# A graph layer on one core: edge attributes for the selectors come from PSUM, two selector products in place of three, other load and tail orders

## The diff under test

ScalarE copies the attributes of an iteration into free columns of two PSUM banks, behind the MLP weights, and `select` reads them there; one selector covers 8 tiles, the other 6 (before: 4, 4 and 6). SyncE loads the edges of an iteration as soon as the hidden product of the one before has read the buffer, between the index loads, and the attributes earlier; ScalarE issues the load of the output tile's channels ahead of its copy of the sums. Behind the loop, VectorE's Newton steps come first, the two adds stand back to back, four warm-up products of TensorE are gone, and its second transposition comes ahead of the last output's first term.

```diff
-PARTS = [(0, FIRST[2]), (FIRST[2], HALF), (HALF, SLOTS)]
+PARTS = [(0, HALF), (HALF, SLOTS)]
...
+    BEHIND = 2 * W_COLS
+    attr_ps = [banks[i][:, BEHIND:BEHIND + n * COMP] for i, n in ((0, HALF), (2, SLOTS - HALF))]
...
+                def edges_of_next(it, half, pair):
+                    sp.wait_ge(s_hid_mm, it * 2 + (half + 1))
+                    load_edges(half, pair)
...
+                for half in range(len(HALVES)):
+                    edges_of_next(1, half, after)
                 with sp.Fori(0, iterations(sp)):
...
-                    for half in range(len(HALVES)):
-                        sp.wait_ge(s_hid_mm, it * 2 + (half + 1))
-                        load_edges(half, following)
                     for q in range(len(INDEX_COLS)):
                         sp.wait_ge(s_prod, it * NG + 2 * (q + 1))
                         load_index(q, following)
-                        if q == 1:
-
-                            sp.wait_ge(s_sel, it * SELECTORS)
+                        if q == 0:
+
+                            sp.wait_ge(s_attr_ps, it * 2)
                             sp.dma_start(attr[:, :], attr_d[:, bass.ds(following * PAIR_ATTR, PAIR_ATTR)])\
                               .then_inc(s_attr, 16)
+                        if q in (1, 2):
+                            edges_of_next(it + 1, q - 1, after)
...
+            def lay_attributes(it, half):
+
+                act.wait_ge(s_attr, it * 16 + 16)
+                act.wait_ge(s_prod, it * NG + 5 + 2 * half)
+                a = half * HALF * COMP
+                nc.scalar.activation(attr_ps[half], attr[:, a:a + attr_ps[half].shape[1]], ACT.Copy)\
+                  .then_inc(s_attr_ps, 1)
...
+                    load_channels(it, tile)
                     stage_sums(it, tile)
                     load_rows(it, tile)
                     silu(it + 1, 1, False)
                     gate_of(it)
+                    lay_attributes(it + 1, 0)
+                    lay_attributes(it + 1, 1)
                     copy_sums(it, 0, NG - 1)
...
-            def select(it, part):
-
-                a, b = PARTS[part]
+            def select(it, half):
+
+                a, b = PARTS[half]
...
-                dve.wait_ge(s_attr, it * 16 + 16)
-
-                dve.wait_ge(s_agg, it * NG + (2, 4, 8)[part])
-                e = attr[:, a * COMP:b * COMP].rearrange("p (j k n) -> p j k n", k=COMP, n=1)\
-                    .to_broadcast([P, b - a, COMP, WINDOW])
+
+                dve.wait_ge(s_w, it * NG + 2 * (half + 1))
+
+                dve.wait_ge(s_agg, it * NG + 4 * (half + 1))
+                e = attr_ps[half].rearrange("p (j k n) -> p j k n", k=COMP, n=1).to_broadcast([P, b - a, COMP, WINDOW])
...
                     select(it, 0)
                     multiply(it, 0)
-                    select(it, 1)
                     multiply(it, 1)
                     add_sums(it, 0, at_node(0))
                     multiply(it, 2)
                     move_window(v, 0, j)
-                    select(it, 2)
+                    select(it, 1)
                     multiply(it, 3)
...
-                add_sums(it + 1, 1, at_node(1), last_turned_ps, 0)
-                end_rows(0)
-                add_sums(it + 1, 0, at_node(0), turned_ps, 1)
-                end_statistics(0)
                 for k in range(NEWTON_OPS):
                     link(newton_step(k, P, moments, half_var, newton, rstd))
+
+                add_sums(it + 1, 1, at_node(1), last_turned_ps, 0)
+                add_sums(it + 1, 0, at_node(0), turned_ps, 1)
                 nc.vector.tensor_scalar(summed[:, :], summed[:, :], moments[:, 0:1], rstd[:, :], ALU.subtract, ALU.mult)\
                   .then_inc(s_prev_norm, 1)
+                end_rows(0)
+                end_statistics(0)
                 end_rows(1)
...
+                if q < 2:
+
+                    pe.wait_ge(s_attr_ps, it * 2 + (q + 1))
...
-                for _ in range(WARM_UP // 2):
-                    nc.tensor.matmul(end_out_ps[1][:, 0:P], ones[:, :], ones[:, :], start=True, stop=True)
...
                 turn(it + 1, 1, last_b=True)
+                turn(it + 1, 0, behind=True)
                 output(end_out_ps[1], [xa_of(LIMIT)])
-                turn(it + 1, 0, behind=True)
```

More of the change, by code:

```diff
@@ L242, in build @@
     iota_ps = banks[0][:, 512 - WINDOW:512]
-    assert 2 * W_COLS <= 512 - WINDOW
+    BEHIND = 2 * W_COLS
+    attr_ps = [banks[i][:, BEHIND:BEHIND + n * COMP] for i, n in ((0, HALF), (2, SLOTS - HALF))]
+    assert BEHIND + HALF * COMP <= 512 - WINDOW
     turned_ps = banks[6]
@@ L266, in build @@
     s_attr = sem("attr_loaded")
+    s_attr_ps = sem("attributes_in_psum")
     s_ones = sem("ones_made")
@@ L407, in _ @@
                     sp.register("sync_pass") as pass_reg, sp.register("sync_step") as step_reg, \
-                    sp.register("sync_tile") as tile_reg, sp.register("stored") as stored_reg:
+                    sp.register("sync_tile") as tile_reg, sp.register("next_tile") as next_tile_reg, \
+                    sp.register("index_pair") as index_reg, sp.register("stored") as stored_reg, \
+                    sp.register("loaded") as loaded_reg:
                 sp.reg_mov(reg, 1)
@@ L412, in _, with to_next_pass @@
                 sp.reg_mov(pass_reg, 0)
+                def to_next_pass():
+                    v, j = pair_of(sp, pair_reg), pass_of(sp, pass_reg)
+                    sp.reg_mov(tile_reg, next_tile_reg)
+                    tile_of(sp, next_tile_reg, first_tile_of(sp, v), j)
+                    advance(sp, pair_reg, pass_reg, step_reg, v, j)
+                def edges_of_next(it, half, pair):
+                    sp.wait_ge(s_hid_mm, it * 2 + (half + 1))
+                    load_edges(half, pair)
+                sp.reg_mov(next_tile_reg, 0)
+                to_next_pass()
+                after = pair_of(sp, pair_reg)
+                for half in range(len(HALVES)):
+                    edges_of_next(1, half, after)
                 with sp.Fori(0, iterations(sp)):
                     it = sp.snap(reg, min_val=1, max_val=pairs * max_passes)
[L415 to L418, removed]
-                    for half in range(len(HALVES)):
-                        sp.wait_ge(s_hid_mm, it * 2 + (half + 1))
-                        load_edges(half, following)
+                    sp.reg_mov(index_reg, pair_reg)
+                    following = pair_of(sp, index_reg)
+                    to_next_pass()
+                    after = pair_of(sp, pair_reg)
                     for q in range(len(INDEX_COLS)):
@@ L434, in _ @@
                 sp.reg_mul(stored_reg, reg, 16)
+                sp.reg_add(loaded_reg, stored_reg, 16)
                 stored = sp.snap(stored_reg, min_val=16, max_val=16 * (pairs * max_passes + 1))
+                loaded = sp.snap(loaded_reg, min_val=32, max_val=16 * (pairs * max_passes + 2))
                 previous = sp.snap(tile_reg, min_val=0, max_val=LIMIT - 1)
@@ L439, in _ @@
                 sp.dma_start(out_d[bass.ds(previous * P, P), :], summed[:, :]).then_inc(s_prev_out, 16)
+                for half in range(len(HALVES)):
+                    sp.wait_ge(s_edges[half], loaded)
             sp.wait_ge(s_end_norm[1], 1)
@@ L539, in silu @@
                   .then_inc(s_hid, 1)
+            def lay_attributes(it, half):
[4 more added lines that the diff above has]
+                  .then_inc(s_attr_ps, 1)
+            for half in (0, 1):
+                lay_attributes(0, half)
             silu(0, 0, True)
@@ L572, in stage_sums, with load_channels, load_rows @@
                 last.then_inc(s_staged, 1)
-            def load_rows(it, tile):
+            def load_channels(it, tile):
                 act.wait_ge(s_fin, it + 1)
                 act.dma_start(xa_t[:, :], xa_d[:, bass.ds(tile * P, P)]).then_inc(s_xa_rows, 16)
+            def load_rows(it, tile):
                 act.wait_ge(s_yv, it + 1)
@@ L1073, in sum_group @@
                     return
-                if g in (0, 2, 4):
-                    pe.wait_ge(s_sel, it * SELECTORS + (1 + g // 2))
+                if g % 4 == 0:
+                    pe.wait_ge(s_sel, it * SELECTORS + (1 + g // 4))
                 if g < 2:
```

## What the kernel has to compute

```python
h_s, h_v = lin1(x) * a                       # a table of 3125 x 160 rows
hid = silu(edge_scalars @ fc_w1 / 8)         # 103125 x 64
w1, w2, w3, w4, w5 = split(hid @ fc_w2 / 8)  # 64, 64, 32, 32, 32 per edge
es, ev = h_s[edge_src], h_v[edge_src]        # a gather per edge
e0, e1 = edge_attr[:, :1], edge_attr[:, 1:4]
mid_s = concat(w1 * es * e0, w4 * einsum('eci,ei->ec', ev, e1) / 3)
mid_v = concat((w2 * es) * e1, w3 * ev * e0, w5 * cross(ev, e1) / 2)
agg = segment_sum(mid, edge_dst) / 4
out = layernorm(x + gate(lin_sc(x) * a + lin2(agg) * a))
```

## The kernel as it stood

| | before |
|---|---|
| median of 3 runs | 1062.59 us (1061.94 to 1064.09) |
| profiled execution, its own time | 1059.92 us |
| its span in the profile | 1058.1 us |
| PE busy | 913.0 us (86%) |
| DVE busy | 774.4 us (73%) |
| POOL busy | 784.3 us (74%) |
| ACT busy | 418.0 us (40%) |
| granted TensorE clock, mean | 0.971 |
| DMA | 114.23 MB, mean 108 GB/s |

### Profiler output for the unedited kernel

One profiled execution on the slowest core, in us unless ns is written; L12 is line 12 of the kernel. 1 busy time (PEld: TensorE's weight loads), 2 busy tenths in 40 slices (PEclk: granted clock), 3 DMA queues, 4 the chain that ended last, 5 costly groups with the idle time before them and its releaser, 6 DMA issues.

```text
span 1058.1 us, 36828 instructions
## 1 busy us (share of the span) xinstructions
PE 913.0 (86%) x10544; PEld 606.7 (57%) x10544; DVE 774.4 (73%) x2320; ACT 418.0 (40%) x1195; POOL 784.3 (74%) x827
## 2 busy tenths in 40 slices
PE   8888989889888888888888889888888898889887
PEld 7555656555556555555565556555555565555555
DVE  6677777777777777777777777777777777777776
ACT  5334343434343434343434343434343434343433
POOL 5777777777777777777777777777777777777773
PEclk9899998999999999999999999999999989999999
DMA  8344443434343434344434343434443433443441
GB/s 247 105 102 110 103 111 101 110 102 110 102 110 102 110 102 110 102 110 102 110 102 110 102 110 102 110 102 110 103 109 103 109 103 109 103 110 103 110 103 40
DMA packets 127349, 114.23 MB, mean 108 GB/s; under 512 B 59714, under 2 KB 105996, under 8 KB 127340
## 3 DMA queue, kind: packets, MB, share of 16 engines
q0 software_dynamic: 38688, 66.08, 24.2%
q1 hardware_dynamic: 60204, 31.91, 11.4%
q10 hardware_dynamic: 28448, 16.13, 5.1%
HBM read 107.12 MB, written 6.92 MB: 108 GB/s over the span
## 4 chain that ended last, share of the span: by engine, by line
POOL 30%; issue 27%; DMA 17%; DVE 12%; PE 7%; DVEq 4%; POOLq 1%; SPq 0%; ACTq 0%; ACT 0%
POOL arena L483 30%; DMA arena<-h_table,index 14%; DVE arena L790 6%; DVE arena L781 3%; PE bank L1086 2%; DMA xa_t<-xa_dram 2%; PE bank L1122 2%; DVEq L329 1%; PE bank L1060 1%; DVEq L348 1%; DVE newton L874 1%; DVEq L776 1%; DVEq L906 1%; DVE rel L934 0%; PE bank L1034 0%
## 5 line engine op out<-in xcount | busy, mean ns | idle before, releaser
L483 POOL DMA_INDIRECT arena<-h_table,index x806 | 771.4, 957 | 256.7 <-issue 222.9
L1086 PE MATMUL bank<-arena,selector 128*32 128x192 f32 (+2 forms) x6448 | 360.9, 331 | 27.5 <-DVE arena L790 25.7
L790 DVE TENSOR_TENSOR arena<-bank,arena 128x288 f32<-128x288 f32 x806 | 332.3, 448 | 0.0
L781 DVE TENSOR_TENSOR arena<-bank,arena 128x256 f32<-128x256 f32 x461 | 179.9, 390 | 184.5 <-DMA arena<-h_table,index 170.3
L1086 PEld LDWEIGHTS bank<-arena,selector 128*32 128x32 f32 x6448 | 235.5, 110 | 88.7 <-DVE arena L790 56.8
L1060 PE MATMUL bank<-weights,hidden 64*128 64x224 f32 x1614 | 228.9, 397 | 0.2 <-DVE arena L790 0.2
L1060 PEld LDWEIGHTS bank<-weights,hidden 64*128 64x128 f32 x1614 | 143.9, 196 | 116.4 <-issue 111.0
L1047 PE MATMUL bank<-edges,weights 128*128 128x512 f32 x232 | 128.2, 637 | 69.9 <-DMA edges<-edges_dram 67.3
L818 DVE TENSOR_TENSOR selector<-arena,attr 128x512 f32<-128x512 f32 x174 | 135.4, 778 | 13.6 <-PE bank L1086 8.6
L538 ACT ACTIVATE hidden<-bank 128x512 f32<-128x512 f32 x116 | 63.1, 544 | 154.2 <-PE bank L1047 152.0
L569 ACT ACTIVATE acc_t<-acc_k 128x512 f32 x57 | 35.9, 630 | 167.0 <-DVE acc_c L839 163.9
(11 more groups left out here) (109 smaller groups left out, 532.6 us busy)
## 6 DMA issues: line engine op xcount, KB each, us to landing
edges<-edges_dram SPq DMA_DIRECT2D x58, 256.0 KB, 2.7
arena<-h_table,index POOLq DMA_INDIRECT x806
edges<-edges_dram SPq DMA_DIRECT2D x58, 192.0 KB
rows_in<-rows_dram ACTq DMA_DIRECT2D x57, 80.5 KB
out_dram<-normed ACTq DMA_DIRECT2D x57, 80.0 KB
xa_t<-xa_dram ACTq DMA_DIRECT2D x57, 64.0 KB
index<-src_dram SPq DMA_DIRECT2D x174, 2.0 KB
attr<-attr_dram SPq DMA_DIRECT2D x58, 28.0 KB
```

Of the source, the lines that this page charges most:

```text
L483: pool.indirect_dma_start(out=gathered[:, j, :], out_offset=None, in_=table, in_offset=bass.IndirectOffsetOnAxis(ap=index[g // 2][:, col:c ...
L781: nc.vector.tensor_tensor(products[:, g, 0:n, AT_ES:].rearrange("p t (a c) -> p t a c", a=2)[:, :, :, 0:S_CH], wv[:, :, 0:2 * S_CH].rearra ...
L790: last = nc.vector.tensor_tensor(bass.AP(arena, products_at + (2 * g + k) * PROD, [[ARENA, P], [KIND_STEP, 3], [V_CH, 3], [1, V_CH]]), kin ...
L1086: last = nc.tensor.matmul(sums_ps[ab][c * WINDOW:(c + 1) * WINDOW, to:to + count * length], selector[:, j * P + c * WINDOW:j * P + (c + 1) ...
```

## On the chip

Change in run time: -1.2%.

| | before | after |
|---|---|---|
| median of 4 runs | 1062.49 us (1061.94 to 1064.09) | 1050.34 us (1049.14 to 1051.88) |
| profiled execution, its own time | 1059.92 us | 1051.88 us |
| its span | 1058.1 us | 1050.1 us |
| granted TensorE clock, mean | 0.971 | 0.993 |

The ratio is 0.9884, 95% interval 0.9869 to 0.9898: the change makes the kernel 12.15 us faster. The two profiled executions are only 8.0 us apart: the one of before is faster than all of its timed ones, the one of after is the slowest of its own.

The account below looks back on a forecast made before the run. The prediction took GpSimd's queue of 806 back-to-back gathers to bound the kernel. From 1062.6 us it took 8.5 us of gather stretch and 1.3 us at the end, giving 1052.8 us, 8 times in 10 between 1049.5 and 1058.0.

Parts of the forecast that it names:

- What bounds the loop: GpSimd's 806 gathers, issued back to back, bound the loop: 14 per iteration at 0.94 + 0.30 us, 17.4 us.
- The gathers' stretch: In the loop, gathers starting inside a selector product lose time; of about 9.7 us lost, 8.5 us should go.
- the one undisturbed gather: In the profile before, a gather overlapping VectorE's products with an operand in PSUM took 0.94 us.
- VectorE's time: In the loop, VectorE has slack, as it waits for gathers and edges; no size of its own given.
- the forecast's way to a slower kernel: In the loop, one-hot and selector in SBUF suffice to hold GpSimd: 0.15 us more per iteration, about 1070 us; slower: 0.05.
- ScalarE's copies: In the loop, two small copies fall into ScalarE's idle time, behind the gate and ahead of the sums' copies.
- The end: Behind the loop, adds back to back and earlier Newton steps give about 1 us, dropped warm-up products up to 0.5 us.
- The sum: For the whole kernel, 1062.6 - 8.5 - 1.3 = 1052.8 us, 8 times in 10 between 1049.5 and 1058.0.

## Looking back

### Why the prediction was right

The main cause of the measured outcome: VectorE's selector products, which read both their operands from SBUF, held up gathers that GpSimd started while they ran (9.3 us over 106 of them), and GpSimd's row of gathers is what sets the length of the loop. With the attributes in PSUM the hold-up is gone (0.2 us over 56). The number that shows it: the changed kernel with nothing altered but the memory of the attributes' copy, SBUF instead of PSUM, took 1058.2 us, and 1050.3 us as changed; the mean of a gather was 955 against 946 ns.

- **What bounds the loop.** The forecast said that GpSimd's 806 gathers, one issued behind the other, do, and that the others have slack. Right. The idle time before the gathers is 256.7 us before and 258.3 us after, nearly all of it the fixed 0.30 us. With the edges and the channels loaded as late as before, TensorE lost 54.4 and 18.2 us waiting and 20.6 us of busy time, and the kernel took 1050.0 us, against 1050.3 us with the early loads.
- **The gathers' stretch.** The forecast read 9.7 us of stretch from the mean of 957 ns and expected 8.5 us of it to go. It was 8.9 us by the busy time (771.4 to 762.5 us), 8.8 us from the first gather's start to the last one's. Nearly all of it was the selector products' doing: 106 gathers that started inside one lost 9.3 us, in the changed kernel 56 lost 0.2 us. The forecast's evidence was thin, as the one undisturbed gather that it showed started ahead of the product and not inside it; that its conclusion holds is shown by at least 248 gathers of the same trace that start inside products with an operand in PSUM and take at most 0.96 us, one of them with 0.66 us to come (0.94 us). The size rests in part on the old kernel's timing: nearly all of its gathers met only the last 0.40 us of a selector product. That the memory of this one operand decides it is shown by the two runs that change little else: to PSUM in the old kernel, 0.2 us of stretch over 96 gathers that start in a selector product, and back to SBUF in the new one, 7.8 us over 66. By which path the product and the gather meet, no trace shows.
- **VectorE's time.** Two selector products of 8 and 6 tiles took 126.2 us in place of 135.4 us for three, 9.2 us less of an engine that has slack, as the forecast said. Products twice as long held nobody up with one operand in PSUM: the forecast's way to a slower kernel (1070 us) needed the one-hot and the selector in SBUF to be enough to hold a gather up; they are not, as a gather that started with 0.99 us of such a product to come took 0.94 us.
- **ScalarE's copies.** They cost 22.9 us of ScalarE and fell into its idle time, as forecast; the change without early edges, merged products and the new end, with these copies in it, took 1051.1 us.
- **The end.** The forecast was 1.0 us for the adds and Newton steps and up to 0.5 us for the dropped warm-up products, 1.3 us in the sum. From VectorE's product of the fifth group to the last store it was 12.35 us before and 11.03 us after, 1.3 us less; TensorE's wait for the second add fell from 1.10 to 0.25 us. The whole kernel with the old order put back took 1052.6 us, 2.2 us more. The part that goes beyond 1.3 us lies, in that trace, ahead of VectorE's product of the fifth group, and no run separates it, nor the warm-up products from the rest. Nor does the 2.2 us add to the rest: with the attributes' memory alone changed the kernel took 1051.1 us, so that the new end, the merged products and the early loads together are worth only 0.8 us on top of it. Whether the merged products cost some of what the new end gives is open, as no run changed them alone.
- **The sum.** Forecast 9.8 us, measured 12.15 us (1062.5 to 1050.3). The term that was too small can't be named for certain. With the attributes' memory alone changed, the kernel was 10.9 us faster than before, where the forecast gave that term 8.5 us; with that memory alone changed back, the new kernel lost 7.9 us. The forecast's rows came from one execution, and that one, at 1059.92 us, was faster than all timed ones of before (1060.24 to 1064.09 us over both sets); from profile to profile the change is 8.0 us, and 9.5 us with the first gather's start set equal, since in the changed kernel's profile it came 1.5 us late (26.84 against 25.36 us). Three variants of the changed kernel had it at 24.79, 24.91 and 25.07 us, so the change does not by itself make it late. The remaining 2.6 us, between the profiled execution of before (1059.92 us) and its median (1062.49 us), stay open; that the gathers are stretched more in other executions would fit, but no trace shows it.

### What to carry to other kernels

Where GpSimd issues indirect DMAs back to back, compare the duration of one with its undisturbed value and look at what VectorE runs when a stretched one starts; a product with both operands in SBUF is the suspect. Here the copy of its small broadcast operand to PSUM, by an engine with idle time, removed the hold-up (9.3 us of stretch before, 0.2 us after). Earlier loads that end large waits of an engine that isn't the bottleneck can bring nothing: 54.4 and 18.2 us of TensorE's waits were worth no time here. A profile of one execution gives the mechanism to a few tenths of a microsecond, but the difference of medians only to a few microseconds in a thousand.

### What the runs showed of the hardware beyond that

- In the traces of the kernel before and of the copy in SBUF, a gather held by a selector product lost the time that the product still had to run, less 0.12 to 0.13 us (0.53 us to come: 0.41 lost; 0.68 us: 0.54 lost; under 0.12 us: nothing). Ten gathers of the copy in SBUF that started up to 0.04 us behind the product's start weren't held; the product then took 1.26 to 1.30 us, against 1.22 us. One in the kernel before that started 0.05 us behind it was held for 0.52 us. So the loss depended on the phase between the two engines: the same product, 1.2 us long, cost 0.54 us in one iteration and nothing in another. In the kernel before, all but three of the gathers that started in a selector product had at most 0.40 us of it to come; with the longer products and the attributes back in SBUF, eight had 0.68 to 1.14 us to come and lost 6.8 of the 7.8 us.
- Behind the loop TensorE's clock fell in one trace (to 0.50), and an idle time of 1.10 us did not decide it alone. In the kernel with PSUM attributes alone and the old end, the granted clock was full until 1041 us and 0.50 of full speed from 1042 to 1045 us. TensorE had stood idle for 1.10 us until 1041.43 us, and the last output's products, the first line below, took 2.18 us. The kernel before had the same idle time at the same place, kept the full clock (1.00 from 1048 to 1052 us) and took 1.31 us, and so did the changed kernel with the old end (1.00 from 1041 to 1045 us), the second line. What makes the difference stays open:

```profile
1041.43 2.18 PE L1140 MATMUL bank<-weights,acc_k 128*128 128x96 f32 x8 [1.10 <-DVE acc_c L855]
```

```profile
1041.94 1.31 PE L1166 MATMUL bank<-weights,acc_k 128*128 128x96 f32 x8 [1.10 <-DVE acc_c L882]
```
